# The instruction order of a six-stage attention kernel, laid out by a list scheduler in place of fixed offsets

**Profile.** One profiled execution on the slowest core, in us unless ns is written; L12 is line 12 of the kernel. 1 busy time (PEld: TensorE's weight loads), 2 busy tenths in 40 slices (PEclk: granted clock), 3 DMA queues, 4 the chain that ended last, 5 costly groups with the idle time before them and its releaser, 6 DMA issues. The chain is left out here.

```text
span 3354.0 us, 38445 instructions
## 1 busy us (share of the span) xinstructions
PE 2766.4 (82%) x14012; PEld 1003.8 (30%) x14012; DVE 1977.0 (59%) x3465; ACT 1674.6 (50%) x1933; POOL 411.4 (12%) x598
## 2 busy tenths in 40 slices
PE   2888888888888888888888888878888888888886
PEld 1423222222222222332332332333222232323244
DVE  1566767767677666546556556446666666464620
ACT  1034555555555555545545555444555555454552
POOL 3210010010010010101110110112111021010101
PEclk8789999999999999999999999989999999999997
DMA  2411311111111121112112112122222221020100
GB/s 93 134 52 46 81 32 48 44 42 45 37 48 39 40 54 45 31 28 53 35 29 53 32 38 57 37 62 64 53 58 59 56 62 49 26 56 26 39 13 11
DMA packets 192507, 159.95 MB, mean 48 GB/s; under 512 B 55744, under 2 KB 181184, under 8 KB 192320
## 3 DMA queue, kind: packets, MB, share of 16 engines
q1 hardware_dynamic: 189456, 153.57, 17.3%
q10 hardware_dynamic: 2864, 3.93, 0.3%
HBM read 120.57 MB, written 27.10 MB: 44 GB/s over the span
## 5 line engine op out<-in xcount | busy, mean ns | idle before, releaser
L745 DVE TENSOR_REDUCE mx<-ps 128x1 f32<-128x512 f32 (+1 forms) x2880 | 1791.3, 676 | 1042.8 <-PE ps L519 1040.9
L667 ACT ACTIVATE E<-ps 128x1024 f32<-128x1024 f32 (+1 forms) x1440 | 1372.7, 1026 | 1040.1 <-PE ps L505 1038.0
L519 PE MATMUL ps<-K,Q 96*128 96x512 bf16 (+1 forms) x3072 | 977.9, 373 | 125.7 <-DVE mx L745 103.1
L505 PE MATMUL ps<-Q,K 99*128 99x512 bf16 (+1 forms) x2880 | 858.2, 385 | 207.8 <-ACT E L667 107.6
L538 PE MATMUL ps<-E,V 128*17 128x512 f32 (+1 forms) x5760 | 729.4, 625 | 100.8 <-ACT E L667 89.5
L519 PEld LDWEIGHTS ps<-K,Q 96*128 96x128 bf16 x3072 | 260.4, 98 | 903.3 <-DVE mx L745 377.2
L505 PEld LDWEIGHTS ps<-Q,K 99*128 99x128 bf16 (+1 forms) x2880 | 231.2, 98 | 616.4 <-ACT E L667 337.3
L538 PEld LDWEIGHTS ps<-E,V 128*17 128x17 f32 (+1 forms) x5760 | 138.4, 99 | 516.9 <-issue 283.4
L908 POOL CAST mp<-nm 128x16 bf16<-128x16 f32 x64 | 16.4, 256 | 1759.6 <-DVE nm L752 1759.6
L613 PE MATMUL ps<-hT,ff 128*128 128x256 f32 x512 | 129.5, 400 | 12.0 <-ACT E L667 10.4
L623 PE MATMUL ps<-ff,hid 128*128 128x256 f32 x512 | 119.2, 387 | 4.6 <-ACT hid L723 3.3
(11 more groups left out here) (80 smaller groups left out, 1018.4 us busy)
## 6 DMA issues: line engine op xcount, KB each, us to landing
K<-k_parts SPq DMA_DIRECT2D x1056, 64.0 KB, 2.3
Q<-q_parts SPq DMA_DIRECT2D x384, 64.0 KB, 2.3
q_parts<-parts SPq DMA_DIRECT2D x32, 384.0 KB, 2.9
k_parts<-parts SPq DMA_DIRECT2D x30, 384.0 KB, 2.8
aT<-O SPq DMA_DIRECT2D x256, 32.0 KB
inverse<-inverses SPq DMA_DIRECT2D x64, 128.0 KB
xs<-in_x SPq DMA_DIRECT2D x4, 512.0 KB, 11.6
ff<-in_ff SPq DMA_DIRECT2D x2, 1024.0 KB, 9.0
```

The source lines that it names most:

```text
L505: last = eng.matmul(ps[0:u.KW[s], sbank(n) + i, :], K[0:KQ + KM, slot, hd, at:at + u.KW[s]], Q[0:KQ + KM, v % N_QUERIES, hd, :], start=Tru ...
L519: last = eng.matmul(ps[:, rbank(n), i * u.KBW[kb]:(i + 1) * u.KBW[kb]], Q[0:KQ, v % N_QUERIES, hd, qt * P:(qt + 1) * P], K[0:KQ, qn % N_QU ...
L667: eng.activation(E[0:u.KW[s], gs % N_EXP, 2 * p:2 * p + 2, :], ps[0:u.KW[s], sbank(n):sbank(n) + 2, :], ACT.Exp, scale=SCALE).then_inc(s_s ...
L745: eng.tensor_reduce(to, of, AX.X, ALU.max).then_inc(s_rfree, 1)
```

**Old kernel.**

| What | Value |
|---|---|
| Time, median of 3 runs | 3354.64 us (3351.75 to 3357.51) |
| The profiled execution's own time | 3356.02 us |
| Its span | 3354.0 us |
| Granted TensorE clock, mean | 0.96 |
| TensorE matmuls busy | 2766.4 us (82%) |
| VectorE busy | 1977.0 us (59%) |
| ScalarE busy | 1674.6 us (50%) |
| GpSimd busy | 411.4 us (12%) |
| Maximum of a find, on VectorE | 2880 times, mean 676 ns |
| Exponential of a score piece, on ScalarE | 1440 times, mean 1026 ns |
| Normalised tile, on GpSimd (line 872) | 80 times, mean 1225 ns |

**Task.**

```python
# layer 0: pre-norm block
h = LN(x);  x = x + attend(q(h), k(h), v(h)) @ out_proj          # a=0: 2048 keys
h = LN(x);  x = x + attend(q(h), k(ctx), v(ctx)) @ co            # a=1: 1601 keys
x = x + gelu(LN(x) @ ff1) @ ff2
# layer 1: gated, modulated, the tokens in two halves
x_i = x_i + g_msa * attend(self, half i)  @ proj                 # a=2: 1024 keys
x_i = x_i + g_mca * attend(half i queries, other half's keys)    # a=3: 1024 keys
x_i = x_i + g_mlp * mlp(mod(LN(x_i)))
```

**Change tried.**

`beside`, `before_the_steps` and the old `order` go. A class `Order` keeps a running time for TensorE, ScalarE, VectorE, GpSimd and the DMA-issuing queue, with a fixed length for each kind of piece, and puts one piece after another into the list. Chains of dependent pieces (`after_block`, `project`, `mlp` and others) run as generators, and transfers are put in when what they need is done by this clock. Three things in the engines' code change with it: `FC2` is put in two halves of four matmul pairs with other pieces allowed between chains but not inside the open bank, the normalised tiles of stage 0 and of one block of stage 5 are written by VectorE and not GpSimd, and the transfers that pack a unit's result are a piece of their own (`PACK`). `W` stays at two steps (`BATCH = 2`).

```diff
+ON_PE = {"S": 0.43, "F": 0.215, "W": 0.87, "FLIP": 0.3, "TR": 1.3, "QK": 1.74, ..., "FC1": 1.74, "FC2": 1.74, ...}
+ON_ACT = {"S": 0.98, "FLIP": 0.58, "TR": 1.55, "QK": 2.76, "FC1": 1.9, "OUT": 0.6, "TABLE": 1.3}
+ON_DVE = {"F": 0.63, "V": 0.69, "OP": 0.69, "FC2": 0.42, ..., "LN": 2.3, "SPLIT": 2.2}
+SWITCH = 0.09
+BATCH = 2
+LANDED = 0.2
+FULL = 1.0
+LATE = 3.0
+S_BIAS = 0.3
+F_WEIGHT = 0.5
...
+    def lay_out(self):
...
+            s, f, d = self.next_scores(), self.next_find(), self.next_dense()
+            w, which = self.next_products()
+            now = self.pe + 0.02
+            by_backlog = []
+            if s is not None and s <= now:
+                by_backlog.append((max(self.act - self.pe, 0) + S_BIAS, 1, lambda: self.scores(s)))
+            if f is not None and f <= now:
+                by_backlog.append((max(self.dve - self.pe, 0) * F_WEIGHT, 0, lambda: self.finds(f)))
+            by_backlog.sort(key=lambda x: x[:2])
+            if d and d[3] < 0 and d[0] <= now:
+                self.dense(*d[:3])
+            elif by_backlog and by_backlog[0][0] < FULL:
+                by_backlog[0][2]()
+            elif d and d[0] + LATE <= now:
+                self.dense(*d[:3])
+            elif w is not None and w <= now + SWITCH:
+                self.products(w, *which)
+            elif d and d[0] <= now:
+                self.dense(*d[:3])
+            elif by_backlog:
+                by_backlog[0][2]()
+            else:
...                                    # the earliest of all of them
+    def next_scores(self):
...
+        if self.pair == 0 and gs >= N_EXP and self.weighed < gs - N_EXP + 1:
+            return None
+        t = max(self.pe, self.s_out[-2])
...
+    def next_find(self):
...
+            if self.step + 0.5 * self.pair < lo - LEAD:
+                return None
+        return max(self.pe, self.r_out[-3], self.q_in[v], self.k_in[v, u.finds[k][0]])
...
+def norm_on_dve(st, b):
+    return st == 0 or (st == 5 and b == 1)
...
 def order():
...
+    return Order().lay_out()
...
                 elif kind == "FC2":
-                    _, st_, b, hf, t = piece
+                    _, st_, b, hf, t, part = piece
...
-                    for f in range(FC):
+                    for f in range(part * FC // 2, (part + 1) * FC // 2):
...
-                    last.then_inc(s_rfull, 1)
+                    if part == 1:
+                        last.then_inc(s_rfull, 1)
...
+                    if norm_on_dve(st_, b):
...
+                        for t in range(TB):
+                            i = b * TB + t
+                            eng.tensor_scalar(h[:, t, :], src[:, t0 + t, :], mv[:, i, 0:1], rstd[:, i:i + 1],
+                                              ALU.subtract, ALU.mult).then_inc(s_h, 1)
...
-                elif kind == "OUT":
+                elif kind == "PACK":
```

More of the change, by code:

```diff
@@ L3 @@
 from contextlib import ExitStack
+from itertools import count
 FP32 = mybir.dt.float32
@@ L40 @@
 AHEAD = 4
+LEAD = 0.5
 class Unit:
@@ L81, in last_unit @@
     return max(u.n for u in UNITS if (u.a, u.b) == (a, b))
[L85 to L100, removed]
@@ L103, in beside @@
[L103 to L110, removed]
-        for c in range(KC):
[L112 to L126, removed]
+ON_PE = {"S": 0.43, "F": 0.215, "W": 0.87, "FLIP": 0.3, "TR": 1.3, "QK": 1.74, "V": 1.74, "OP": 1.74, "FC1": 1.74, "FC2": 1.74, "MV": 2.4,
+         "MG": 1.74}
@@ new lines, with __init__, at, put @@
+ON_ACT = {"S": 0.98, "FLIP": 0.58, "TR": 1.55, "QK": 2.76, "FC1": 1.9, "OUT": 0.6, "TABLE": 1.3}
+ON_DVE = {"F": 0.63, "V": 0.69, "OP": 0.69, "FC2": 0.42, "MV": 0.4, "MG": 1.4, "MAX": 0.25, "INVERT": 0.25, "LN": 2.3, "SPLIT": 2.2}
+ON_POOL = {"LN": 6.3, "MAX": 1.6, "SPLIT": 2.4, "DIVIDE": 1.3, "PRE": 2.4}
+SWITCH = 0.09
+BATCH = 2
+LANDED = 0.2
+ISSUE = 0.45
+MOVED = 2.4
+FULL = 1.0
+LATE = 3.0
+S_BIAS = 0.3
+F_WEIGHT = 0.5
+class Order:
+    def __init__(self):
+        self.plan = []
+        self.pe = self.act = self.dve = self.pool = self.sp = 0.0
+        self.s_out, self.r_out = [-9.0, -9.0], [-9.0, -9.0, -9.0]
+        self.events, self.number = [], count()
+        self.steps = [(u, s) for u in UNITS for s in range(u.KT)]
+        self.step, self.pair = 0, 0
+        self.find = (0, 0)
+        self.exped, self.weighed, self.waiting = {}, 0, []
+        self.laid, self.q_in, self.k_in, self.q_stored, self.k_stored, self.acc = {}, {}, {}, {}, {}, {}
+        self.chains = []
+        self.open = None
+        self.table = "exp"
+        self.modulated = False
+        self.unstored = self.packs = self.spreads = self.divides = self.projected = 0
+        self.blocks, self.block = [], None
+    def at(self, t, todo):
+        self.events.append((t, next(self.number), todo))
+        self.events.sort(key=lambda e: e[:2])
+    def put(self, *piece):
+        self.plan.append(piece)
+    def on_act(self, t, length, table=None):
+        if table and table != self.table:
+            length += ON_ACT["TABLE"]
+            self.table = table
+        self.act = max(self.act, t) + length
+        return self.act
+    def on_dve(self, t, length):
+        self.dve = max(self.dve, t) + length
+        return self.dve
+    def on_pool(self, t, length):
+        self.pool = max(self.pool, t) + length
+        return self.pool
+    def on_sp(self, t, n):
+        self.sp = max(self.sp, t) + n * ISSUE
+        return self.sp + MOVED
+    def after(self, condition, todo):
+        if condition():
+            todo()
+        else:
+            self.at(self.pe + 0.3, lambda: self.after(condition, todo))
+    def out(self, v):
+        self.put("OUT", v)
+        t = self.on_act(self.pe, ON_ACT["OUT"])
+        self.acc[v] = t
+        self.at(t, lambda: self.after(lambda: self.spreads == v and self.projected >= v // G, lambda: self.pack(v)))
+    def pack(self, v):
+        self.put("PACK", v)
+        self.packs += 1
+        self.at(self.on_sp(self.pe, 5), lambda: self.invert(v))
+    def invert(self, v):
+        self.put("INVERT", v)
+        t = self.on_dve(self.pe, ON_DVE["INVERT"])
+        self.at(t + 0.1, lambda: self.bounce(v))
+    def bounce(self, v):
+        self.put("BOUNCE", v)
+        self.at(self.on_sp(self.pe, 1), lambda: self.after(lambda: self.divides >= v // 2, lambda: self.spread(v)))
+    def spread(self, v):
+        self.put("SPREAD", v)
+        self.spreads += 1
+        t = self.on_sp(self.pe, 1)
+        if UNITS[v].g % 2:
+            self.at(t, lambda: self.divide(v))
+    def divide(self, v):
+        self.put("DIVIDE", v)
+        self.divides += 1
+        t = self.on_pool(self.pe, ON_POOL["DIVIDE"])
+        u = UNITS[v]
+        if u.g == G - 1:
+            self.blocks.append(self.after_block(u.a, u.b, t))
+            self.next_block()
+    def next_block(self):
+        if self.blocks and self.block not in self.chains:
+            self.block = self.blocks.pop(0)
+            self.chains.append(self.block)
+            self.advance(self.block, None)
+    def load_q(self, v):
+        u = UNITS[v]
+        if (u.a, u.b) not in self.q_stored or self.q_stored[u.a, u.b] > self.pe:
+            self.at(self.q_stored.get((u.a, u.b), self.pe) + 0.5, lambda: self.load_q(v))
+            return
+        self.put("LOADQ", v)
+        self.q_in[v] = self.on_sp(self.pe, 6)
+    def load_k(self, v, kb):
+        u = UNITS[v]
+        key = u.a, u.k0 // BLK + kb
+        if key not in self.k_stored or self.k_stored[key] > self.pe:
+            self.at(self.k_stored.get(key, self.pe) + 0.5, lambda: self.load_k(v, kb))
+            return
+        self.put("LOADK", v, kb)
+        self.k_in[v, kb] = self.on_sp(self.pe, 6)
+    def maximum(self, v):
+        self.put("MAX", v)
+        t = self.on_pool(self.on_dve(self.pe, ON_DVE["MAX"]) + 0.1, ON_POOL["MAX"])
+        self.chains.append(self.flip(v, t))
+        self.advance(self.chains[-1], None)
+    def flip(self, v, t):
+        t = yield t, ("FLIP", v), -4.0
+        self.put("LAY", v)
+        self.laid[v] = t + MOVED
+    def split(self, a, which, b):
+        self.put("SPLIT", a, which, b)
+        t = self.on_pool(self.on_dve(self.pe, ON_DVE["SPLIT"]) + 0.1, ON_POOL["SPLIT"])
+        self.at(t, lambda: self.store(a, which, b))
+    def store(self, a, which, b):
+        self.put("STORE", a, which, b)
+        self.unstored -= 1
+        (self.q_stored if which == "q" else self.k_stored)[a, b] = self.on_sp(self.pe, 2) + 0.5
+    def norm(self, st, b):
+        self.put("LN", st, b)
+        t = self.on_dve(self.pe, ON_DVE["LN"] + (1.6 if norm_on_dve(st, b) else 0))
+        return self.on_pool(t + 0.1, 1.3 if norm_on_dve(st, b) else ON_POOL["LN"]) + (1.7 if norm_on_dve(st, b) else 0)
+    def project(self, t, a, which, b):
+        for c in range(KC):
+            t = yield t, ("QK", a, which, b, c), 0
+        self.unstored += 1
+        self.at(t, lambda: self.split(a, which, b))
+    def values(self, t, a, i):
+        yield t, ("V", a, i), 0
```

(240 more changed lines are left out.)

18 lines of the change are left out of this document (11 added, 7 removed).

**After the run.** New time over old: 0.9028, so faster.

The changed kernel takes 3031.10 us (3030.24 to 3031.56, median of 4 runs) against 3356.07 us for the kernel before: a ratio of 0.9028, 95% interval 0.9007 to 0.9048. That is 325 us less. The profiled execution took 3030.24 us and has a span of 3028.4 us.

What follows compares the result with a forecast made beforehand. TensorE was taken to bound the kernel, held up by its own order. About 225 us of regained waits and some 15 us from start and tail gave 3354.6 - 240 = 3115 us, range 2990 to 3270 us.

Steps and rivals of the forecast that it cites:

- held up by its own order: Attention stages: TensorE busy 85% of the time, no engine full, idle time set by what stands next in the list.
- 55 to 60% of TensorE's waits before finds, scores and products comes back: Over 2900 us, these three idle TensorE 396.7 us; about 225 us of it was to be regained.
- closely following matmuls overlap more: On TensorE, matmuls that follow one another closely also overlap more; no size was given.
- the 240 us that were forecast: Whole kernel: total saving, about 225 us of TensorE's waits and some 15 us from the start and tail.
- Some 15 us from the start and the tail: Start and tail of the kernel, where the normalised tiles leave GpSimd: some 15 us saved.
- the scheduler fills both rings, of finds and of scores, before a product goes out: Attention cycle of 6.79 us: both filled before a product, behind which VectorE ran dry for 1.63 us.
- The named way to the other side: At 64 units, loads and chains issued too late stall TensorE some 1.5 us each: 3450 us; slower had chance 0.09.
- rule to feed ScalarE and VectorE first: Attention list: scores or finds go by whichever consumer has the smaller backlog, dense pieces fill what is left; no separate size.

**Why the prediction was right, and where it was off.**

**Direction and mechanism held.** The forecast was 3115 us, with TensorE as the bound, held up by its own order. Measured: 3031.1 us, 325 us less and not 240 us. The main cause of the gain is the order of the list: with the old order and all of the new engine code the kernel took 3339.68 us, only 0.5% less than before. So the mechanism is the forecast's. The largest single part that was isolated is that finds no longer stand in rows longer than their three banks. In the kernel before, 945 of the 2880 finds stood in 214 rows of four or more; in the changed kernel 207 stand in 19, counted in the lists. With that alone done in the old order (two finds behind every score, one changed line) the kernel took 3181.98 us, 171 us or 5.1% less. Of the 325 us that leaves 154 us, if the parts simply add: some 18 us for the engine code, and about 136 us for how dense pieces, scores and finds follow each other. A part of these is the grouping of the MLP's first products, which saves changes between the Gelu and exp tables: with them laid apart again the changed kernel took 3104.07 us in one run, 73 us more. Of these, 43 us lie in the second and fourth stages, with three MLPs each, and 30 us in the third, where a chain ended late. How the other part splits was not isolated.

**The estimate that 55 to 60% of TensorE's waits before finds, scores and products comes back, about 225 us,** was too high. In the middle of the kernel they fell from 396.7 us to 17.9 + 124.4 + 97.2 = 239.5 us, so 157 us or 40% came back. The finds gave nearly all of theirs, 95 us. The scores gave 66 us and the products nothing, because a new wait, for the copy of a unit's result, took the place of the old one.

**That closely following matmuls overlap more** was said and put at zero in the sum. This is the term that made the total come out low: TensorE's busy time fell by 85 us, to 2681.4 us, with the same 14012 matmuls, while the busy times of its five largest groups still add up to the same 2814 to 2815 us. A score or find that follows at once starts under the tail of the one before it; at a gap each tail is counted in full, and there are 821 fewer gaps. Idle time alone fell by 241 us. That this is almost the 240 us that were forecast is luck: the waits before finds, scores and products gave 157 us of it in the middle of the kernel and not 225 us, and the transposes, below, more than the forecast had for them.

**Some 15 us from the start and the tail,** where the normalised tiles leave GpSimd, held. The first score starts at 166.6 us and not 180.7 us, and the stretch behind the last unit is 2.0 us shorter. With the old order and the new engine code these are 168.4 us and 3.4 us, so they come from the engine code. TensorE's idle time before the transposes of the normalised tiles fell by more, 42 us over the whole kernel, since other pieces now fill it (before, then after):

```profile
L556 PE MATMUL ps<-ident,h 128*128 128x128 f32 x192 | 29.7, 305 | 72.7 <-POOL h L872 71.1 <-ACT E L667 1.7
L802 PE MATMUL ps<-ident,h 128*128 128x128 f32 x192 | 26.8, 285 | 30.9 <-DVE h L1029 30.9
```

The 27.3 us before the transposes of the row maxima went to 0.0 us.

**That the scheduler fills both rings, of finds and of scores, before a product goes out** is only part of it. VectorE still runs dry behind a product, 1.35 us against 1.63 us. What shortened the cycle of two steps from 6.79 to 6.06 us is the other side of the product: the next score starts 2.07 us after the product's start, 3.25 us before, since it no longer stands behind a fourth find that waits 0.35 us for VectorE.

**The named way to the other side,** late chains that stall TensorE some 1.5 us at each of 64 units and bring the kernel to 3450 us, was real and too small to win: TensorE stalls at 15 units, 76.9 us in all, 5.1 us each. The waits of the changed kernel, the longest by engine and line (waiting for: us in total, times, longest us):

```profile
ACT E L915 <- PE ps L751: 703.3, 569, 4.7
...
ACT O L933 <- DMA aT<-O: 176.8, 15, 19.3
```

Once a block, at 15 units, the copy of a unit's result waits for the transfers that pack the unit before it, which in turn wait until the previous block's output projection has read the packed result. The scheduler puts the copy into the list as soon as the packing before it has been put there (`packs == u.n` in `Order.products`), and does not ask whether it has landed. The timeline of the changed kernel shows the price:

```profile
1304.25 0.60 ACT L933 ACTIVATE O<-ps 128x512 f32<-128x512 f32 x1 [8.81 <-DMA aT<-O]
1304.90 3.62 PE L784 MATMUL ps<-E,V 128*17 128x512 f32 x16 [5.23 <-ACT O L933]
```

TensorE stands still for 5.23 us, and its product then takes 3.62 us, since the granted clock is 0.50 from 1304.9 to 1308.4 us, the level of 1.2 GHz. All 15 copies lie beside such a stretch, and these hold 85 us of the 266 us that the changed kernel spends at half clock. The kernel before has no such wait: all 64 copies waited for the product only. In the fourth stage the late chains also bunch the finds: 11 finds are laid between the ends of units 46 and 47 and 63 in the next unit. The windows of the changed kernel over these two units:

```profile
2328.30:2361.70 33.40, 28.55 (x138) 10.87 (x139) 12.20 (x22) 19.63 (x25) 6.07 (x5) 1.00 0.38 111
2361.70:2407.60 45.90, 42.25 (x168) 11.39 (x167) 39.08 (x66) 17.38 (x19) 5.89 (x12) 0.78 0.13 35
```

In the first VectorE is busy 12.20 of 33.4 us, in the second 39.08 of 45.9 us at a clock of 0.78. The fourth stage gained little: 614.0 us before, 600.8 us after. With dense pieces laid as soon as they are ready, and nothing else changed, the kernel took 2861.24 us in one run, this stage 514.2 us, and TensorE no longer waits for the copy of `O`. The scheduler's rule to feed ScalarE and VectorE first, on which the forecast leaned, is thus not what is good about it. It costs about 170 us; that the late dense chains are the reason is shown for the 76.9 us of waits for the copy, and argued from the clock and the bunched finds for the rest.

**What to carry to other kernels.**

Where one in-order list feeds several engines through small rings, count the pieces that stand in a row for one ring: a row longer than the ring stops the bounding engine for everything behind it, and one line that spreads them gave half of what a whole scheduler gave. In a list scheduler, try the long dependent chains ahead of filling backlogs: here that was worth 170 us in one run. That the rough clock should wait for landings and not for issues is suggested by the 15 late copies, and was not tried by itself. When matmuls are packed closer, expect the bounding engine's busy time to fall too, not only its idle time.

**What the runs showed of the hardware.**

A change of ScalarE's table between Gelu and exp costs ScalarE the load and no more. Groups of table loads on ScalarE in the kernel before:

```profile
L723 ACT ACT_TABLE_LOAD x29 | 37.2, 1283 | 31.4 <-PE ps L613 31.0
L667 ACT ACT_TABLE_LOAD x28 | 35.9, 1283 | 0.5
```

Its timeline has the Gelu at 1445.84 us for 1.57 us, the load at 1447.43 us and the exponential at 1448.72 us, so the whole change costs ScalarE 1.3 us. The changed kernel has 15 and 14 of these loads, and 51 with the FC1 pieces laid apart, where a block took 6.6 us longer. The Trainium skill ("ScalarE: Activation LUTs", section "What ACT_TABLE_LOAD costs") gives 1283 ns for the load, with which the trace agrees, and a drain of about 1380 ns on top, which it does not show between these instructions.

The clock drops at such waits and shows in single products. After 5.23 us of standing still the product took 3.62 us for 1.91 us; with two finds behind every score in the old order it did so too after gaps of 2.13 and 1.28 us close together. The changed kernel's mean clock is 0.956 against 0.96 before, although its TensorE is busy 89% of the span and not 82%: its 15 waits for the copy cost it the clock again and again, 85 of 266 us at half clock. The Trainium skill ("TensorE: Matmul & The Clock Gate", section "Terms") puts the penalty at the throttled time times the share of the clock that is missing. By it the 146 us less at half clock, with dense pieces laid as soon as they are ready, are an estimate of 73 us; the product's two lengths, 3.62 and 1.91 us, agree with it, and TensorE's busy time fell by 64 us.
